# Chunks around the scores of the opposite half, and a causal mask of one product a head

**Trace summary.** How to read it: one execution, slowest core, us unless ns; L and a number is a source line. 1 busy time by engine, 2 the same in 40 slices (tenths; PEclk the granted TensorE clock), 3 DMA queues, 4 the chain that set the end, 5 groups by cost and what they waited for, 6 DMA issues and landing times. The chain is left out here.

```text
span 1164.9 us, 25736 instructions
## 1 busy us (share of the span) xinstructions
PE 1008.1 (87%) x8747; PEld 670.3 (58%) x8747; DVE 792.9 (68%) x2379; ACT 701.3 (60%) x1249; POOL 333.2 (29%) x458
## 2 busy tenths in 40 slices
PE   4768899999999999999869999975888887999973
PEld 3454233333333333333348999974566667999953
DVE  2767988889988899989418888748654442333246
ACT  0441165666666566666769888847834447777643
POOL 2012157720000000000002555540027730766620
PEclk9997598999999899999989999997989998999988
DMA  4343432313111311130335666423043343544252
GB/s 102 91 131 94 137 121 82 93 53 105 39 38 41 95 37 36 37 105 2 91 96 157 201 198 199 132 72 92 1 136 100 100 98 120 164 152 144 84 141 81
DMA packets 130390, 116.46 MB, mean 100 GB/s; under 512 B 26643, under 2 KB 115068, under 8 KB 130266
## 3 DMA queue, kind: packets, MB, share of 16 engines
q1 hardware_dynamic: 117076, 85.02, 26.1%
q0 software_dynamic: 11680, 29.36, 7.5%
q10 hardware_dynamic: 1510, 0.49, 0.2%
HBM read 74.35 MB, written 39.55 MB: 98 GB/s over the span
## 5 line engine op out<-in xcount | busy, mean ns | idle before, releaser
L1159 ACT ACTIVATE probs<-ps 128x1024 f32<-128x1024 f32 (+3 forms) x384 | 290.8, 813 | 193.1 <-PE ps L1068 133.4
L1186 DVE CUSTOM_DVE_ANT_0 masked<-ps,strip_q 128x384 bf16<-128x384 f32 (+3 forms) x512 | 233.6, 485 | 28.4 <-PE ps L1031 23.9
L1031 PE MATMUL ps<-ks,qs 48*128 48x512 bf16 (+3 forms) x768 | 230.4, 351 | 16.5 <-DVE maxima L1189 5.7
L1291 POOL DMA_INDIRECT y_rows<-y,places x156 | 158.2, 1014 | 136.2 <-DVE y L1323 92.4
L1189 DVE TENSOR_REDUCE maxima<-ps 128x1 f32<-128x512 f32 x256 | 176.2, 688 | 23.8 <-PE ps L1031 20.8
L1084 PE MATMUL ps<-probs,vs 128*32 128x256 f32 (+3 forms) x2048 | 180.8, 429 | 0.3 <-ACT o_sb L1149 0.3
L1031 PEld LDWEIGHTS ps<-ks,qs 48*128 48x128 bf16 x768 | 63.8, 94 | 188.0 <-DVE maxima L1186 50.3
L1058 PE MATMUL ps<-qs,ks 51*128 51x512 bf16 (+3 forms) x768 | 155.0, 337 | 9.5 <-ACT probs L1159 7.7
L738 POOL DMA_INDIRECT x_slots<-XN,slot_of x128 | 125.1, 977 | 59.2 <-issue 37.7
L848 POOL COPY vs<-V 128x256 f32<-128x256 f32 x16 | 6.3, 405 | 248.0 <-PE ps L1084 248.0
L2139 ACT ACTIVATE hid<-ps,vec 128x256 f32<-128x256 f32 x156 | 59.2, 493 | 28.2 <-PE ps L1275 28.1
(11 more groups left out here) (261 smaller groups left out, 1757.6 us busy)
## 6 DMA issues: line engine op xcount, KB each, us to landing
x_slots<-blank POOLq DMA_DIRECT2D x6, 1872.0 KB, 12.8
w<-in_L_ffn_w_dram SPq DMA_DIRECT2D x86, 128.0 KB, 2.8
wg<-in_L_ffn_wg_dram SPq DMA_DIRECT2D x39, 256.0 KB
picked<-in_L_ffn_w_dram SPq DMA_DIRECT2D x39, 256.0 KB
picked<-y_rows SPq DMA_DIRECT2D x32, 256.0 KB, 4.9
xs<-x_slots SPq DMA_DIRECT2D x19, 288.0 KB, 3.0
picked<-x_slots SPq DMA_DIRECT2D x19, 288.0 KB
qk_parts<-probs SPq DMA_DIRECT2D x36, 128.0 KB, 2.4
```

Of the source, the lines that this page charges most:

```text
L1031: pe.matmul(ps[:, bank, 0:w], qs[g][rows, a, qb * P:(qb + 1) * P], ks[g][rows, a, kt * TILE:kt * TILE + w], start=True, stop=True).then_in ...
L1159: act.activation(probs[:, s % 2, 2 * pair:2 * pair + 2, 0:w], ps[:, 2 + 2 * (k % 2):4 + 2 * (k % 2), 0:w], ACT.Exp)\
L1186: dve.tensor_tensor_reduce(masked[:, BANKS.index(bank), 0:w], ps[:, bank, 0:w], strip_q[:, TILE - w:], 1.0, NEG, ALU.add, ALU.max, accum_o ...
L1291: pool.indirect_dma_start(y_rows[layer], bass.IndirectOffsetOnAxis(ap=places[:, s % PLACES, j:j + 1], axis=0), y[:, s % 2, j, :], None, bo ...
```

**Timings so far.**

| what | value |
|---|---|
| median of 3 runs | 1169.92 us (1161.87 to 1170.78) |
| the profiled execution's time | 1166.68 us |
| its span | 1164.9 us |
| TensorE busy | 1008.1 us (87%) |
| VectorE busy | 792.9 us (68%) |
| ScalarE busy | 701.3 us (60%) |
| mask products of 64 columns (L1064) | x512, 69.1 us |
| mask products of 128 columns (L1068) | x512, 73.5 us |
| chunk products (L1031) | x768, 230.4 us |

**Reference program.**

```python
def _L0_attn_ref(x, Wq, Wk, Wv, Wo):
    b, t, _ = x.shape                      # 4, 1024
    h, d = (16, 8)
    scale = d ** (-0.25)
    q = (x @ Wq).reshape(b, t, h, d) * scale
    k = (x @ Wk).reshape(b, t, h, d) * scale
    v = (x @ Wv).reshape(b, t, h, d)
    dot = jnp.einsum('bqhd,bkhd->bhqk', q, k)
    causal = jnp.tril(jnp.ones((t, t), dtype=bool))
    dot = jnp.where(causal[None, None], dot, -jnp.inf)
    attn = jax.nn.softmax(dot, axis=-1)
    out = jnp.einsum('bhqk,bkhd->bqhd', attn, v).reshape(b, t, h * d)
    return out @ Wo
x = L0_attn_x
xn = _layernorm(x)
x = x + _L0_attn_ref(xn, ...) + _L0_ffn_ref(xn, ...)   # then layer 1: attention and FFN again
```

**Change tried.** In the interleaving, each half step of the unit loop now runs a chunk, a pair of scores, a chunk and a part of the values products, where before it was scores, chunk, scores, chunk, values, chunk, values, chunk, chunk. The first of the two scores is that of the half that the chunk before did not use. The chunks are ordered so that their halves alternate strictly (before, two chunks of a half followed each other). A step's chunks go one to each of the first four places and the rest to the last, where they were spread evenly over five. The mask of a diagonal block is one product a head over all 128 partitions (`mask_q` by `identb`), where it was two products a head over 64 partitions, 64 and 128 columns wide; the tiles that those needed, and GpSimd's instructions that filled them in the first phase, are gone.

```diff
@@ -889,7 +876,9 @@
                 wide = [c for c in all_of if c[4] == TILE]
                 narrow = [c for c in all_of if c[4] < TILE]
                 assert len(wide) == len(narrow)
-                return [c for pair in zip(wide, narrow) for c in pair]
+
+                first = [c for pair in zip(wide[0::2], narrow[1::2]) for c in pair]
+                return first + [c for pair in zip(narrow[0::2], wide[1::2]) for c in pair]
 
             CHUNKS = chunks_of(0) + chunks_of(1)
             NC = len(CHUNKS)
@@ -899,13 +888,18 @@
             STEPS = [(qt, kb) for qt in range(2) for kb in range(4 * (qt + 1))]
             NS = len(STEPS)
             LAST_RETURN_STEP, RETURN_STEP, SHIFT_STEP = 1, 5, 7
+
+            def spots(lo, hi):
+
+                some = [min(hi, lo + i) for i in range(PARTS)]
+                return some + [hi]
 
             work = [4 - max(0, kb - 4 * qt) for qt, kb in STEPS]
             cuts = []
             for first in (0, NS // 2):
                 total = sum(work[first:first + NS // 2])
                 edges = [HALFC * sum(work[first:first + i]) // total for i in range(NS // 2 + 1)]
-                cuts += [[lo + i * (hi - lo) // PARTS for i in range(PARTS + 1)] for lo, hi in zip(edges, edges[1:])]
+                cuts += [spots(lo, hi) for lo, hi in zip(edges, edges[1:])]
             DVE_STEPS = 6
 
 
@@ -1023,6 +1017,7 @@
 
                 def first_pass(uses, b, g, lo, hi):
 
+                    p = 1
                     for i in range(lo, hi):
                         p, a, qb, kt, w = CHUNKS[i]
                         n, bank = uses.take()
@@ -1030,6 +1025,7 @@
                         rows = slice(p * HALF, p * HALF + ROWS)
                         pe.matmul(ps[:, bank, 0:w], qs[g][rows, a, qb * P:(qb + 1) * P],
                                   ks[g][rows, a, kt * TILE:kt * TILE + w], start=True, stop=True).then_inc(max_ready, 1)
+                    return p
 
                 def turn_shift(uses, b, g):
                     n, bank = uses.take()
@@ -1046,27 +1042,22 @@
                         m = pe.transpose(ps[:, bank, j * P:(j + 1) * P], o_sb[:, j * P:(j + 1) * P], ident[:])
                     m.then_inc(o_turned, 1)
 
-                def scores(b, g, s, pair):
+                def scores(b, g, s, pair, last):
+
                     qt, kb = STEPS[s]
                     k = 2 * s + pair
                     skip = max(0, kb - 4 * qt) * P
                     pe.wait_ge(exp_done, b * (2 * GROUPS * NS) + 2 * g * NS + k + 1)
                     diagonal = kb >= 4 * qt
                     banks = [ps[:, 2 + 2 * (k % 2) + p, :] for p in range(2)]
-                    for p in range(2):
+                    for p in (1 - last, last):
                         rows = slice(p * HALF, p * HALF + ROWS + 3)
                         m = pe.matmul(banks[p][:, 0:TILE - skip], ks[g][rows, pair, kb * P:(kb + 1) * P],
                                       qs[g][rows, pair, qt * TILE + skip:(qt + 1) * TILE],
                                       start=True, stop=not diagonal)
                     if diagonal:
-                        for p in range(2):
-                            half = slice(p * HALF, (p + 1) * HALF)
-                            pe.matmul(banks[p][:, 0:HALF], half_ident[half, HALF:3 * HALF],
-                                      half_mask_k[half, HALF:P], start=False, stop=False)
-                        for p in range(2):
-                            half = slice(p * HALF, (p + 1) * HALF)
-                            m = pe.matmul(banks[p][:, 0:P], half_ident[half, 0:P], half_mask_k[half],
-                                          start=False, stop=True)
+                        for p in (1 - last, last):
+                            m = pe.matmul(banks[p][:, 0:P], mask_q[:], identb[:], start=False, stop=True)
                     m.then_inc(score_ready, 1)
 
                 def values(b, g, s, part):
@@ -1101,18 +1092,17 @@
 
                         def first_pass_part(i):
                             if ahead:
-                                first_pass(uses, bn, gn, off + edges[i], off + edges[i + 1])
-
-                        scores(b, g, s, 0)
-                        first_pass_part(0)
-                        scores(b, g, s, 1)
-                        first_pass_part(1)
+                                return first_pass(uses, bn, gn, off + edges[i], off + edges[i + 1])
+                            return 1
+
                         for part in range(2):
+                            half = first_pass_part(2 * part)
+                            scores(b, g, s, part, half)
+                            first_pass_part(2 * part + 1)
                             if s > 0:
                                 values(b, g, s - 1, part)
                             elif has_last:
                                 values(bl, gl, NS - 1, part)
-                            first_pass_part(2 + part)
                         first_pass_part(4)
                         if s == LAST_RETURN_STEP and has_last:
                             turn_output(uses, bl, gl, 1)
```

In the first phase these are gone (and `POOL_READY` is 10 + N_EXP + 3):

```diff
-                cnt.mark(pool.memset(wide_ident[:], 1.0))
...
-                cnt.mark(pool.memset(wide_k[:], 0.0))
...
-                cnt.mark(pool.affine_select(wide_ident[:], wide_ident[:], [[1, 4 * HALF]], ALU.is_equal, 0.0, -HALF, -1))
...
-                cnt.mark(pool.affine_select(wide_k[:], wide_k[:], [[1, 3 * HALF]], ALU.is_ge, NEG, -HALF, -1))
...
-                for half in range(2):
-                    rows = slice(half * HALF, (half + 1) * HALF)
-                    for dst, src, n in ((half_ident, wide_ident, 3 * HALF), (half_mask_k, wide_k, P)):
-                        cnt.mark(pool.tensor_copy(dst[rows, 0:n], src[rows, half * HALF:half * HALF + n]))
-                        cnt.settle()
```

More of the change, by code:

```diff
@@ L138, in two_layers @@
         mask_q = sb("mask_q", [P, P], BF16)
-        half_ident = sb("half_ident", [P, 3 * HALF], BF16)
         strip_q = sb("strip_q", [P, TILE], F32)
-        half_mask_k = sb("half_mask_k", [P, P], BF16)
         order = sb("order", [P, N_EXP], F32)
@@ L231, in two_layers @@
             A = sb("A", [P, 2, NROT, D], F32, c)
-            wide_ident = sb("wide_ident", [P, 4 * HALF], BF16, c)
-            wide_k = sb("wide_k", [P, 3 * HALF], BF16, c)
             small_in, pool_steps, gens_in, pe_round, dve_round = (
@@ L304, in _ @@
                 cnt.settle()
-            POOL_READY = 12 + N_EXP + 3
+            POOL_READY = 10 + N_EXP + 3
             @block.tensor
```

**Effect.** The kernel now needs 4.6% more time.

The changed kernel takes 1.0455 times the time of the one before (95% interval 1.0384 to 1.0527): 1222 us against 1170 us. Two more runs of it, 1261 and 1267 us, had a lower granted clock (0.90 against 0.94 over the span) and are left out. The forecast was 1154 us; the loss is some 52 us.

A forecast was written before the change was run, and what follows sets the result against it. It took VectorE's waits for chunks that TensorE delivers late as the bound in layer 0's attention: 1169.9 - 17 (order) + 1 (last unit) = 1154 us, between 1138 and 1168.

The forecast's parts named there:

- the mask to cost nearly nothing either way: Diagonal blocks, layer 0's attention: a 256-column set repeated after 0.21 us; two whole-height 128-column products after two scores, also about 0.21.
- The way to slower: At 256 diagonal sites whole-height masks block both halves, 13 us, and late second scores starve ScalarE: 1183 us; slower 0.07.
- The gain from the order: Layer 0's attention: chunks sharing time with opposite-half scores free about 3.6 us a unit of about 29; 17 us taken.
- a chunk behind two scores run alone: Unit loop before the change: such a chunk shared no time; sharing now frees about 0.15 us a pair, 24 pairs a unit.
- The forecast's cap of 38 us: VectorE's idle time caps the gain: 10% of about 380 us in which chunks run.
- A loss of 1 to 2 us in the last unit: Last unit, without chunks: second scores stand behind values products, so ScalarE may lose 1 to 2 us; 1 in the sum.

**Why the prediction was wrong.**

**The main cause: the mask product over all 128 rows cannot share the array with the half-height products around it, and TensorE pays about 0.1 us each time the form changes.** The forecast took the mask to cost nearly nothing either way: a diagonal set of scores came again after 0.21 us, and two full-height masks behind two scores were to come to about 0.21 us too. That step failed: such a set took 0.44 us. With the full-height mask alone, in the old order, the kernel took 1.0351 times the time before (1.0281 to 1.042), 41 us of the 52. With the changed kernel's mask put back to the old products over 64 rows the time was that of before, 1.0004 (0.9969 to 1.0039). And with one product a head as in the change, of the same 128 columns but over 64 rows, which leaves out half of the mask, it was 1.0039 (0.9995 to 1.0083): not the number of products or the columns cost the time, but the height. The trace shows it at each diagonal pair of scores: the mask's weight loads stood idle 67.8 us in all against 14.5, and a pair that came again after 0.21 us took 0.44, about 0.11 us extra on going to full height and 0.11 us on coming back. With twice as many such changes, each mask right behind its own head's scores, a pair took 0.74 us and the kernel 1.1577 times the time before. The Trainium skill states the rule, in "TensorEngine Tiling (Array Packing)", Key Properties: "Mode switching requires drain". By that rule the array empties between a 64-row and a 128-row product, and the trace agrees, with 0.10 to 0.11 us a change at the full clock. A weight load of the mask itself takes 97 ns in the profile; whether the 0.1 us is the emptying or a load that nothing covers, no run here tells apart.

**Two things the trace adds.** First, the price belongs to the form and not to the height alone: values products, 128 rows by 32 columns of the array, start as late behind the full-height mask as half-height scores do (0.10 us more than its columns). They cost 0.09 to 0.10 us behind half-height products too, in the kernel before as well, so at the 74 of 256 pairs where they follow the mask directly in the changed kernel, the mask brought one new change and not two. Second, the clock can be taken out. The time from one unit's turned shift to the next is that of a unit; its median over the units in which the granted clock was 1.00:

| kernel | a unit at granted clock 1.00 |
|---|---|
| before | 28.77 us |
| full-height mask alone | 31.65 us |
| full-height mask, each right behind its own head's scores | 36.47 us |
| new order with the old mask | 28.94 us |
| the same, chunks spread evenly | 28.73 us |
| new order, one half-height product a head | 28.61 us |
| before, without any mask | 27.99 us |
| the changed kernel | 31.93 us |

Over 16 units the changed kernel loses 3.16 us each, 51 us; the mask accounts for 2.88 us and the order for 0.17 us.

**The way to slower was named, but priced at a quarter.** The forecast's strongest rival had the full-height mask block both halves, at 0.05 us a pair, 13 us. It measured 0.22 us a pair beyond the columns, 56 us of TensorE's time over 256 pairs. 0.05 us is what 128 columns take; the time of the change of form, twice a pair, was left out.

**The gain from the order did not come.** The forecast had chunks beside scores of the other half free 3.6 us of TensorE a unit, and VectorE's idle time shrink by 17 us. With the order alone the time did not move, 1.0004, and a unit at full clock took 28.94 us against 28.77. The first step that failed is the one that had a chunk behind two scores run alone in the kernel before. The 0.60 us in which three 512-wide scores passed there held a chunk as well, which started with the first of them. TensorE's busy time fell by only 5.9 us in 11 units, 0.5 us a unit. By an estimate from the starts and columns of the products between 240 and 560 us, 39 of 85 us of chunk columns had a product of the other half beside them before, and 49 of 84 us with the new order; but the scores lost part of their own sharing, 72 to 68 us, as a chunk beside one score leaves the other head's score alone. VectorE's waits rose from 26.5 to 34.4 us, and TensorE's from 16.0 to 22.0 us: it runs its program in order and holds values products back for up to 0.9 us behind a chunk whose bank VectorE frees only after its output and shift chain. Spreading the chunks evenly again brought VectorE's waits down to 29.7 us and the time not at all (1.0047, 1.0006 to 1.0087), so neither the chunks' bunching at a step's front nor the sum of VectorE's waits is the reason. What sets a unit's 28.8 us is thereby open; that it is the output and shift chain was argued from the traces and not tried by moving it.

**How little freed time of TensorE is worth here.** Leaving the old mask out altogether gave 0.9918 (0.9872 to 0.9965), 10 us, though its products are 142.6 us of busy time and some 20 us of columns. The forecast's cap of 38 us, read from VectorE's idle share, was far above what even less work on TensorE returned.

**Smaller points.** A loss of 1 to 2 us in the last unit, where second scores stand behind values products, was not measured apart. The mask alone and the order alone come to 1.0355 together and the changed kernel to 1.0455, with intervals that touch. At full clock the two costs add up to 3.05 us a unit and the changed kernel loses 3.16, so there they cost only some 2 us more in company over 16 units; whether the rest of the difference is more than the spread of the few runs is open.

**What to carry to other kernels.**

Where products of 64 rows run in pairs in the two halves of TensorE's array, keep everything between them at that form: two half-height products can be cheaper than one full-height one with fewer columns and loads, and full-height products between them cost 0.21 to 0.22 us here beyond their columns, whether there were one or two. If one is needed, put several of them together, since the price is paid by the change and not by the product; setting it next to a product that changes the form anyway should help too, which was not tried. Before sharing is counted as gain, list every product that starts in the same stretch, so that sharing which is already there is not counted again. And before an engine's idle time is counted as gain, ask what else holds the pace: here VectorE's waits went up and down by 5 to 8 us in 11 units without the time following.

**What the runs showed of the hardware that was not expected.**

- A change between 64-row and 128-row products cost 0.10 to 0.11 us each way at the full clock: scores with 0.107 us of columns held the array 0.21 us ahead of a mask, and a mask with 0.053 us of columns 0.16 us ahead of scores. A change from 128 by 128 to 128 by 32 (mask to values products, 0.22 us for 0.107 us of columns) cost as much. It appears in the profile as idle time of the weight loads with the releaser "issue" (64.1 us over 512 loads), while TensorE's own busy share stays at 87%.
- With twice as many changes the granted clock fell: it was 0.67 from 240 to 320 us and 0.83 from 400 to 480 us, with TensorE busy 78.19 us of 80 in both; with half as many changes it was 1.00 in both stretches, busy 76.59 and 76.74 us. At 0.66 from 440 to 480 us it stood at each of its two levels, 1.2 and 2.4 GHz, for parts of the stretch. What makes it fall was not tried apart; it had run from 395 to 420 us at 0.98 to 1.00 with TensorE busy without a gap.
